# Normalising x in place on ScalarE in layers 2 and 3, and copying adj during the recurrence

## What was changed

The statistics phase also computes shift = -mean * rstd, one VectorE instruction more. In layer 2 and in the preparation of the last layer ScalarE writes rstd * x + shift over x, TensorE transposes from x, and the buffers x2 and x3, VectorE's normalisation and GpSimd's copies back are gone. ScalarE's other work in both moves one pair later in its stream. GpSimd no longer waits for the normalised pair. Layer 1 keeps its way. The 64 copies of adj are issued in the recurrence's block instead of layer 0's.

```diff
@@ statistics phase, VectorE @@
-                    nc.vector.reciprocal(rstd[:, :], std[:, :])
+                    nc.vector.reciprocal(rstd[:, :], std[:, :]).then_inc(rstd_ok, 1)
+                    dve.wait_ge(rstd_ok, 1)
+                    nc.vector.scalar_tensor_tensor(shift[:, :], mean[:, :], -1.0, rstd[:, :], ALU.mult, ALU.mult)
@@ new function @@
+        def normalise_here(g):
+
+            for q, c in QS:
+                x, b = duo(x_all, g)[:, c], 2 * g + q
+                last = nc.scalar.activation(x, x, ACT.Identity, bias=column(shift, b), scale=column(rstd, b))
+            return last
@@ layer 0, SyncE @@
-                for b in range(B):
-                    rows = adjt[b].rearrange("(s r) i -> s (r i)", r=ROWS)
-                    sp.dma_start(e_rows[b].rearrange("s (h k) c -> (s h) k c", h=2),
-                                 rows.unsqueeze(1).to_broadcast([2 * PPG, SPREAD, ROWS * P])).then_inc(staged, 16)
@@ recurrence, SyncE @@
+                for b in range(B):
+                    rows = adjt[b].rearrange("(s r) i -> s (r i)", r=ROWS)
+                    sp.dma_start(e_rows[b].rearrange("s (h k) c -> (s h) k c", h=2),
+                                 rows.unsqueeze(1).to_broadcast([2 * PPG, SPREAD, ROWS * P])).then_inc(staged, 16)
                 sp.wait_ge(staged, 16 * B)
@@ layer 2, GpSimd @@
-                    pool.wait_ge(n_ok, g + 1)
                     nc.gpsimd.tensor_tensor(apart(ah[:, u, :]), apart(duo(adj_t, g)), twice(ident), ALU.add).then_inc(ah_ok, 1)
-                    nc.gpsimd.tensor_copy(duo(x_all, g), x2[:, u, :]).then_inc(cp_ok, 1)
@@ layer 2, TensorE @@
-                            last = nc.tensor.transpose(ps_t[:, u, c], x2[:, u, c], ident)
+                            last = nc.tensor.transpose(ps_t[:, u, c], duo(x_all, g)[:, c], ident)
@@ layer 2, ScalarE @@
                     if live(0):
-                        act.wait_ge(t_ok, g + 1)
-                        if is_later(g, 2):
-                            act.wait_ge(u_ok, g - 1)
-                        nc.scalar.copy(x2t[:, u, :], ps_t[:, u, 0:2 * P]).then_inc(xt_ok, 1)
+                        normalise_here(g).then_inc(n_ok, 1)
                     if live(1):
                         j, v = g - 1, 1 - u
+                        act.wait_ge(t_ok, j + 1)
+                        if is_later(j, 2):
+                            act.wait_ge(u_ok, j - 1)
+                        nc.scalar.copy(x2t[:, v, :], ps_t[:, v, 0:2 * P]).then_inc(xt_ok, 1)
+                    if live(2):
+                        j = g - 2
                         d = columns2(dinv[:, 1, :], j)
@@ layer 2, VectorE @@
-                    if live(0):
-                        if is_later(g, 2):
-                            dve.wait_ge(t_ok, g - 1)
-                            dve.wait_ge(cp_ok, g - 1)
-                        normalise2(x2[:, u, :], g).then_inc(n_ok, 1)
@@ preparation of the last layer, GpSimd @@
-                        pool.wait_ge(n_ok, g + 1)
                         if is_later(g, RING):
                             pool.wait_ge(q_ok, g - RING + 1)
                             pool.wait_ge(a2_out[u], g * 4 - u * 4)
                         nc.gpsimd.tensor_tensor(a2[:, u, :], duo(adj_t, g), duo(adj_t, g), ALU.mult).then_inc(sq_ok, 1)
-                        nc.gpsimd.tensor_copy(duo(x_all, g), x3[:, u % 2, :]).then_inc(cp_ok, 1)
@@ preparation, TensorE, ScalarE and VectorE: as in layer 2 @@
...
```

More of the change, by code:

```diff
@@ L77, in build @@
         std = sb("std", [P, B])
+        shift = sb("shift", [P, B])
         rstd = sb("rstd", [P, B])
@@ L173, in rstd_phase @@
                 std_ok = cx.enter_context(nc.semaphore(name + "_std"))
+                rstd_ok = cx.enter_context(nc.semaphore(name + "_rstd"))
                 @block.vector
@@ L230, in build @@
                 for n in ("ah_ok", "xs_ok", "s_ok", "st_ok", "o_ok", "t_ok", "r_ok"))
-            @block.sync
-            def _(sp):
-                for b in range(B):
-                    rows = adjt[b].rearrange("(s r) i -> s (r i)", r=ROWS)
-                    sp.dma_start(e_rows[b].rearrange("s (h k) c -> (s h) k c", h=2),
-                                 rows.unsqueeze(1).to_broadcast([2 * PPG, SPREAD, ROWS * P])).then_inc(staged, 16)
             @block.gpsimd
@@ L582, in ps @@
                 return cx.enter_context(nc.psum_tensor("l2_" + name, [P, 2, 512], F32))
-            x2, x2t, ah, sup, t_o = (tmp(n, [P, 2, 2 * P]) for n in ("x2", "x2t", "ah", "sup", "t"))
+            x2t, ah, sup, t_o = (tmp(n, [P, 2, 2 * P]) for n in ("x2t", "ah", "sup", "t"))
             ps_t, ps_u, ps_o = ps("ps_t"), ps("ps_u"), ps("ps_o")
-            n_ok, cp_ok, ah_ok, t_ok, xt_ok, u_ok, sup_ok, o_ok, to_ok, r_ok = (
+            n_ok, ah_ok, t_ok, xt_ok, u_ok, sup_ok, o_ok, to_ok, r_ok = (
                 cx.enter_context(nc.semaphore("l2_" + n))
-                for n in ("n_ok", "cp_ok", "ah_ok", "t_ok", "xt_ok", "u_ok", "sup_ok", "o_ok", "to_ok", "r_ok"))
+                for n in ("n_ok", "ah_ok", "t_ok", "xt_ok", "u_ok", "sup_ok", "o_ok", "to_ok", "r_ok"))
             @block.gpsimd
@@ L644, in body @@
                         for q, c in QS:
-                            last = nc.scalar.activation(sup[:, v, c], ps_u[:, v, c], ACT.Copy, scale=d[:, q:q + 1])
+                            last = nc.scalar.activation(sup[:, u, c], ps_u[:, u, c], ACT.Copy, scale=d[:, q:q + 1])
                         last.then_inc(sup_ok, 1)
-                run_steps(act, PAIRS, 1, body)
+                run_steps(act, PAIRS, 2, body)
             @block.vector
@@ L669, in body @@
                         dve.wait_ge(to_ok, j + 1)
-                        dve.wait_ge(cp_ok, j + 1)
+                        dve.wait_ge(n_ok, j + 1)
                         nc.vector.tensor_tensor(duo(x_all, j), t_o[:, v, :], duo(x_all, j), ALU.add).then_inc(r_ok, 1)
@@ L687, in build @@
             RING = 4
-            x3, x3t = (tmp(n, [P, 2, 2 * P]) for n in ("x3", "x3t"))
+            x3t = tmp("x3t", [P, 2, 2 * P])
             rfs, a2, rest = (big[:, n * 1024 + 4096:(n + 1) * 1024 + 4096].rearrange("p (u c) -> p u c", u=RING) for n in range(3))
@@ L691, in build @@
             ps_t, ps_f, ps_q = ps("ps_t"), ps("ps_f"), ps("ps_q")
-            n_ok, cp_ok, sq_ok, hi_ok, rest_ok, mid_ok, lo_ok, t_ok, xt_ok, f_ok, rfs_ok, q_ok, y_ok = (
+            n_ok, sq_ok, hi_ok, rest_ok, mid_ok, lo_ok, t_ok, xt_ok, f_ok, rfs_ok, q_ok, y_ok = (
                 cx.enter_context(nc.semaphore("l3p_" + n))
-                for n in ("n_ok", "cp_ok", "sq_ok", "hi_ok", "rest_ok", "mid_ok", "lo_ok", "t_ok", "xt_ok", "f_ok", "rfs_ok", "q_ok", "y_ok"))
+                for n in ("n_ok", "sq_ok", "hi_ok", "rest_ok", "mid_ok", "lo_ok", "t_ok", "xt_ok", "f_ok", "rfs_ok", "q_ok", "y_ok"))
             rf_out = [cx.enter_context(nc.semaphore(f"l3p_rf_out{u}")) for u in range(RING)]
@@ L745, in body @@
                         for q, c in QS:
-                            last = nc.tensor.transpose(ps_t[:, u % 2, c], x3[:, u % 2, c], ident)
+                            last = nc.tensor.transpose(ps_t[:, u % 2, c], duo(x_all, g)[:, c], ident)
                         last.then_inc(t_ok, 1)
@@ L770, in body @@
                     if live(0):
[L771 to L774, removed]
+                        normalise_here(g).then_inc(n_ok, 1)
                     if live(1):
-                        j, v = g - 1, (u - 1) % RING
+                        j, v = g - 1, (u - 1) % 2
+                        act.wait_ge(t_ok, j + 1)
+                        if is_later(j, 2):
+                            act.wait_ge(f_ok, j - 1)
+                        nc.scalar.copy(x3t[:, v, :], ps_t[:, v, 0:2 * P]).then_inc(xt_ok, 1)
+                    if live(2):
+                        j, v = g - 2, (u - 2) % RING
                         act.wait_ge(f_ok, j + 1)
@@ L783, in body @@
                         nc.scalar.copy(cut[:, v, 0, :], ps_f[:, v % 2, 0:2 * P]).then_inc(hi_ok, 1)
-                run_steps(act, PAIRS, 1, body, RING)
+                run_steps(act, PAIRS, 2, body, RING)
             @block.vector
@@ L788, in body @@
                 def body(g, u, live):
[L789 to L793, removed]
                     if live(2):
```

## The computation

```python
x = layernorm(x + L0(x, adj))          # relu(D^-1/2 (adj + I) D^-1/2 x W^T + b)
x = layernorm(x + L1(x, adj))          # three gates from (adj off the diagonal) @ (x W + b), then a GRU
x = layernorm(x + L2(x, adj))          # D^-1/2 (adj + I) D^-1/2 (x theta) + bias
x = layernorm(x + L3(x, adj, adj))     # continuous filters:

# layernorm(x) = (x - mean) / sqrt(var + 1e-5)
# L1's recurrence, over the 128 nodes t of each graph:
r = sigmoid(a_r + h @ W_hr + b_hr); z = sigmoid(a_z + h @ W_hz + b_hz)
m = tanh(a_m + r * (h @ W_hm + b_hm)); h = (1 - z) * m + z * h
# L3, with 64 offsets, softplus(x) - ln 2 as ssp:
g  = exp(coeff * (e[:, :, :, None] - offsets) ** 2)       # 64 x 128 x 128 x 64
Wf = (ssp(g @ W1.T + b1) @ W2.T + b2) * A[:, :, :, None]
y  = einsum('bjf,bijf->bif', r @ Wa.T, Wf * A[:, :, :, None])
y  = ssp(y @ Wd1.T + bd1) @ Wd2.T + bd2
```

## The kernel as it stood

| | |
|---|---|
| three runs | 4042.14, 4051.92, 4057.8 us |
| the profiled execution | 4038.24 us, span 4036.5 us |
| TensorE, VectorE, ScalarE, GpSimd busy in the span | 92%, 71%, 77%, 4% |
| 40 to 140 us: DMA share | 0.95 to 1.02 |
| 100 to 120 us: busy time of any compute engine | 0.00 us |
| 120 to 140 us: granted TensorE clock | 0.62 |
| 300 to 400 us (recurrence): TensorE busy, DMA share | 85.59 us, 0.00 |
| 640 to 660 us (layer 2): VectorE, ScalarE, GpSimd busy | 19.51, 9.54, 11.67 us |
| 700 to 720 us (preparation of the last layer): the same | 18.80, 9.20, 16.22 us |
| 700 to 720 us: DMA share | 0.62 |

### Its profile

The page is one execution under the profiler, slowest core; times in us unless marked ns, Lnnn a source line. Parts: engine busy times, 40 slices in busy tenths (PEclk is TensorE's granted clock), DMA queues, the critical chain, the costliest instruction groups (busy, mean ns, idle before and its releaser), DMA issues. The chain is left out here.

```text
span 4036.5 us, 68279 instructions
## 1 busy us (share of the span) xinstructions
PE 3710.8 (92%) x26528; PEld 2819.3 (70%) x26528; DVE 2865.0 (71%) x3740; ACT 3122.7 (77%) x3801; POOL 155.7 (4%) x261
## 2 busy tenths in 40 slices
PE   6688886699999999999999999999999999999996
PEld 6577765566677777777777767777767776777774
DVE  4235569676777777777777777777777777777778
ACT  3245554688889888899899888989889888888883
POOL 2110006300000000000000000000000000000000
PEclk9899989899999999999999999999999999999998
DMA  9400001899998989988888998889999999999892
GB/s 296 137 1 1 1 1 43 204 248 245 252 255 265 252 254 256 262 265 263 264 267 261 248 243 256 262 265 255 243 252 264 241 255 242 260 254 254 262 247 68
DMA packets 208862, 874.26 MB, mean 217 GB/s; under 512 B 45344, under 2 KB 61856, under 8 KB 142880
## 3 DMA queue, kind: packets, MB, share of 16 engines
q1 hardware_dynamic: 207952, 868.30, 79.0%
q10 hardware_dynamic: 592, 1.58, 0.1%
HBM read 855.12 MB, written 48.23 MB: 224 GB/s over the span
## 5 line engine op out<-in xcount | busy, mean ns | idle before, releaser
L924 PEld LDWEIGHTS l_ps_y<-big 128*128 128x128 f32 x16384 | 1871.0, 192 | 182.4 <-issue 182.4
L924 PE MATMUL l_ps_y<-big 128*128 128x128 f32 x16384 | 1968.7, 278 | 0.6 <-DVE big L995 0.6
L995 DVE SCALAR_TENSOR_TENSOR big<-big,adj_t 128x1024 f32<-128x1024 f32 x1024 | 1249.2, 1220 | 599.1 <-DMA adj_t<-a_rows_dram 382.4
L963 ACT ACTIVATE big<-l_ps_v,col 128x1024 f32<-128x1024 f32 x1024 | 1086.8, 1113 | 403.4 <-PE l_ps_v L899 400.4
L984 DVE TENSOR_TENSOR big<-l_ps_rf,wt 128x1024 f32<-128x1024 f32 x1024 | 1249.2, 1220 | 194.5 <-PE l_ps_rf L912 192.1
L899 PE MATMUL l_ps_v<-big,w 64*128 64x512 f32 x2344 | 552.9, 591 | 16.6 <-ACT big L954 16.4
L912 PE MATMUL l_ps_rf<-big,pick 64*128 64x512 bf16 x2048 | 395.9, 383 | 90.0 <-DMA big<-adj_parts_dram 43.2
L899 PE MATMUL l_ps_v<-l_gauss_more,w 64*128 64x512 f32 x1752 | 411.7, 589 | 0.0
L912 PEld LDWEIGHTS l_ps_rf<-big,pick 64*128 64x128 bf16 x2048 | 100.4, 93 | 445.2 <-DVE big L984 250.1
L899 PEld LDWEIGHTS l_ps_v<-big,w 64*128 64x128 f32 x2344 | 226.0, 189 | 165.3 <-issue 140.5
L950 ACT ACTIVATE big<-big,col 128x1024 f32<-128x1024 f32 x293 | 324.3, 1147 | 12.1 <-DMA big<-e_rows_dram 12.1
(11 more groups left out here) (119 smaller groups left out, 2324.3 us busy)
## 6 DMA issues: line engine op xcount, KB each, us to landing
adj_t<-a_rows_dram SPq DMA_DIRECT2D x512, 1024.0 KB, 19.3
big<-e_rows_dram SPq DMA_DIRECT2D x293, 512.0 KB, 21.1
l_gauss_more<-e_rows_dram SPq DMA_DIRECT2D x219, 512.0 KB, 20.8
e_rows_dram<-in_adjt_dram SPq DMA_DIRECT2D x64, 512.0 KB, 18.4
adj_parts_dram<-l3p_cut SPq DMA_DIRECT2D x96, 64.0 KB, 1.8
big<-adj_parts_dram SPq DMA_DIRECT2D x256, 24.0 KB
a_rows_dram<-big SPq DMA_DIRECT2D x32, 128.0 KB, 2.0
out_dram<-x_all SPq DMA_DIRECT2D x16, 256.0 KB, 2.4
```

The lines of the kernel that those rows point to most:

```text
L924: last = nc.tensor.matmul(ps_y[:, 0:P], ws[:, w, c], ha[:, w, c], start=s == 0 and u == 0 and j == 0, stop=s == PPG - 1 and u == 1 and j = ...
L963: nc.scalar.activation(ha[:, (2 * r + u) % WS, :], ps_v[:, u, :], ACT.Softplus, bias=col[:, C_B1:C_B1 + 1]).then_inc(sp_ok, 1)
L995: nc.vector.scalar_tensor_tensor(dst, dst, -LN2, sides, ALU.add, ALU.mult).then_inc(ha_ok, 1)
```

## Forecast, written ahead of the run

Leaving the long last stage unchanged, it took SyncE's issuing to bound layer 0's end and the last preparation, and the product-scaling loop layer 2: 37.4 + 2 + 1 + 10 - 1 = 49 us off 4052, so 4003 us, between 3984 and 4022.

## On the chip

Run time went down by 1.3%.

| | before | after | ratio, 95% interval |
|---|---|---|---|
| first measurement, medians | 4054.86 us | 3988.46 us | 0.9872 [0.9833, 0.9911] |
| measured again, medians | 4045.51 us | 4015.89 us | 0.9896 [0.9849, 0.9943] |
| the profiled execution, span | 4036.5 us | 3993.4 us | |

A forecast was written before the change was run, and what follows sets the result against it.

The forecast's parts named there:

- layer 0's end: End of layer 0: nothing computes while SyncE issues copies; moving them into the recurrence removes 38.0 us less 0.6, giving 37.4.
- an ordinary change of phase: After layer 0: about 0.6 us that remains between phases, taken off the 38.0 us of pause.
- The strongest way to a slower kernel: Recurrence: about 47 steps wait 1.2 us each for instructions late behind the copies, taking back 56 us (4059 us); held unlikely.
- Layer 1's clock: Start of layer 1: TensorE no longer starts with a cold clock (0.62), an estimated 2 us gained.
- Layer 2: Layer 2: product-scaling loop sets 1.88 us per pair, ScalarE has room for 0.7 us of normalising; gain 0 to 2 us.
- The last layer's preparation: Before the last stage: VectorE and GpSimd lose work, SyncE's 128 stores need 65 us instead of 75.5; about 10 us gained.
- The statistics phases: Four statistics phases: the extra VectorE instruction costs 1 us in all.

## Review

### Why the prediction was right, and where its terms were off

**The main cause.** The forecast was 4003 us, 49 us faster than 4052, and 37.4 of them from layer 0's end. The changed kernel takes 0.9872 [0.9833, 0.9911] of the time when first measured and 0.9896 [0.9849, 0.9943] when measured again, which is 52 and 42 us of 4052. The cause is that before the change all compute engines stood still for 38.04 us after layer 0, until SyncE had issued the last of its 64 copies of adj; after it the pause is 0.30 us. Moving the copies alone, with everything else as before, took the kernel from 4042.3 to 3998.65 us (0.9873). Changing the normalisation alone left it at 4044.15 (0.9996).

**Why the copies cost so much.** In the forecast it was said that a phase can't end before all its engines have, and that SyncE needed 87.2 us to issue the copies. This held in both directions. In the changed kernel with 32 of the copies put back into layer 0, they were issued 12 us before the layer's end and the pause stayed at 0.30 us; with all 64 put back it was 41.08. From 42 to 92 us the DMA engines' share was 1.00 in both, and the last statistics of layer 0 began at 89.5 us in both. So it is the issuing that costs, and not the traffic. The forecast took 0.6 us off for an ordinary change of phase, and 37.0 us came for its 37.4: the pause fell by 37.7, and layer 0 ended 0.7 us later.

**The copies beside the recurrence.** The strongest way to a slower kernel, at 4059 us, was that 47 recurrence steps would wait 1.2 us each for instructions that come late behind the copies; no row gave the 1.2 us. They don't wait: with the copies moved and nothing else changed, the recurrence takes 275.6 us, before 275.9. In the changed kernel it takes 277.3, and as much with the copies put back into layer 0, so this small loss is not theirs and its cause is open.

**Layer 1's clock.** Here a step failed. It was said that layer 1 would no longer start with a cold TensorE clock, worth 2 us. Stretches of the kernel before, around its first transposes of layer 1 at 130.91 us, and then of the changed kernel, where they come at 94.15 us (busy us of PE, PEld, DVE, ACT, POOL, then granted TensorE clock, DMA share, GB/s):

```profile
130.00:132.00 2.00, 0.69 (x2) 0.29 (x2) 1.52 (x4) 0.36 (x1) 1.06 (x2) 0.50 1.01 340
134.00:136.00 2.00, 1.54 (x5) 0.67 (x4) 1.28 (x4) 0.37 (x1) 0.00 (x0) 0.72 1.00 348
...
90.00:94.00 4.00, 0.00 (x0) 0.00 (x0) 2.96 (x13) 0.26 (x1) 0.00 (x0) 0.60 0.00 0
94.00:96.00 2.00, 1.39 (x3) 0.79 (x4) 1.02 (x3) 0.37 (x1) 1.83 (x4) 0.50 0.01 4
98.00:100.00 2.00, 1.54 (x5) 0.81 (x4) 1.07 (x3) 0.37 (x1) 0.00 (x0) 0.50 0.00 0
100.00:102.00 2.00, 2.00 (x10) 1.30 (x9) 0.92 (x2) 0.00 (x0) 0.00 (x0) 0.74 0.00 0
```

TensorE still rests for 6.65 us in the statistics phase, the grant falls to 0.50, its lower level of 1.2 GHz, and layer 1 starts cold as it did after the long pause. The grant even comes back later, 6 to 8 us after the first transposes, before 3 to 5. From its first transpose to the recurrence layer 1 takes 163.9 us, before 163.0, and 162.9 with the copies moved alone. So the term of 2 us is worth nothing. The step took the low clock of the old trace for a price of the long pause, when a short pause has the same price.

**Layer 2.** The forecast gave the relief of VectorE 0 to 2 us, and the sum took 1, since the loop from product to scaling to product sets 1.88 us per pair with or without VectorE's normalisation. In the two profiled executions this is exact: 1.88 and 1.87 us per pair, 68.4 us from the first transpose to the next preparation in both, so the term came to nothing. ScalarE's normalisation of a pair takes 0.87 us, where 0.7 were allowed, and still fits: the idle time before the scaling fell from 0.99 to 0.23 us. But VectorE had hardly any slack, and in the kernel with only the copies moved its normalisation ran beside GpSimd's addition in the later part of layer 2, took 1.08 instead of 0.59 us per pair, and layer 2 took 5.7 us more. None of the six traces with the new normalisation has this: layer 2 takes 67.4 to 68.6 us in them. How often the old one does is open, as one trace of the two with it has it.

**The last layer's preparation.** The forecast was that SyncE's issuing of the stores stops the gain, at 65 us for 128 stores back to back, where 75.5 had been. The mechanism was right and the size off: 10 us were forecast and 4.5 came (89.8 to 85.3 us; in single traces the new preparation took 84.2 to 86.0 us and the old one 89.8 and 92.1). SyncE issues one pair's four stores in 2.07 us, 66 us for 32 pairs, and 5 more go to the start and to a few slow issues: 71.2 us instead of the 65 that twelve back-to-back issues promised. That SyncE holds the stage is shown by storing the three bf16 parts of a pair with two transfers instead of three, so that it issues three stores per pair instead of four: 1.66 us per pair, and 11.2 us less in the preparation.

**The statistics phases.** The new VectorE instruction and its wait were put at 1 us for all four phases, and this held in the one phase that was read: the first normalisation comes 0.27 us later behind the reciprocal (93.49 - 92.37 us, before 130.25 - 129.40), which would be 1.1 us for four.

**The remainder.** The sum was 37.4 + 2 + 1 + 10 - 1, or 49 us. The traces give 37.0 at layer 0's end, 38.4 up to the last stage (the long main part of the last layer, behind its preparation), and 43.1 for the whole span. That the whole time comes so near to the forecast is in part luck: the terms for the clock, layer 2 and the preparation had 8.5 us too much, and the whole time can't show that, since the last stage varies by more. It took between 3210.1 and 3244.9 us over the eight traces, 3215.0 before, and 3210.1 and 3234.9 in two of the changed kernel itself. Without it the traces repeat within 1 us:

| what was changed | span without the last stage, one number per trace |
|---|---|
| nothing | 821.5 us |
| copies moved alone | 791.3 us |
| normalisation alone | 823.6 us |
| both (the change) | 783.3 and 783.8 us |
| both, 32 copies left in layer 0 | 781.9 us |
| both, three stores per pair | 770.3 and 769.5 us |

The normalisation alone gains nothing here: its trace has the pause 3.0 us and the recurrence 1.4 us longer than before, against 4.3 us gained in the preparation. The change is worth about 38 us in this count. The 66 us between the first medians are more than the traces account for.

### What to carry to other kernels

Look for stretches in which no compute engine works, and ask which engine's stream ends last in the block: an engine that only issues transfers counts too. Transfers that are needed much later belong in a phase that lasts longer than their issuing, and that can be shown to be undisturbed by them. When many small stores go out through one engine, count its issues (here 0.5 us each) as a stage's floor before relieving any other engine.

### What was not expected of the hardware

- Issuing is not cheap when the DMA engines are full: the 64 copies took 87.2 us of SyncE's time (1.4 us each), and 90.0 us beside the recurrence. The first two of them took 1.27 us together, and single later ones up to 4.9 us each; a short store takes 0.5. The Trainium skill, page "Perfetto Trace Analysis", section "DMA Instruction — HWDGE (DVE, Sync)", says that the profiler's row of such a transfer covers the issue and not the movement of the data. The trace agrees: in the median a copy lands 18.4 us after its issue.
- A recurrence of 128 short dependent steps took 275.6 us with the DMA engines at a share of 0.99 for its first 100 us, and 275.9 us with them at 0.01 or less.
- The same code in layer 2 has two rhythms within one execution, 1.88 and 2.24 us per pair, and in the slower one VectorE's and GpSimd's operations meet in every pair.
- ScalarE's two normalisations of a pair take 0.87 us together, VectorE's 0.59 us when nothing disturbs them.
